# Attention on one Trainium2 core: the products of probabilities and values in four parts of 32 query rows instead of two of 64

**Profiler page.** How to read it: one execution, slowest core, us unless ns; L and a number is a source line. 1 busy time by engine, 2 the same in 40 slices (tenths; PEclk the granted TensorE clock), 3 DMA queues, 4 the chain that set the end, 5 groups by cost and what they waited for, 6 DMA issues and landing times. The chain is left out here.

```text
span 2403.4 us, 47018 instructions
## 1 busy us (share of the span) xinstructions
PE 2344.8 (98%) x15904; PEld 2133.4 (89%) x15904; DVE 1508.3 (63%) x3759; ACT 1129.5 (47%) x2678; POOL 1068.1 (44%) x1201
## 2 busy tenths in 40 slices
PE   7999999999999999999999999799999999999997
PEld 6899999999999988988989998689999999999996
DVE  7777777777777764555555555645555555555555
ACT  5665656565656654555555555522222222222222
POOL 4866666666666740222222222323333433333434
PEclk9999999999999999999999999999999999999999
DMA  4111111111111122222222222321111111111110
GB/s 156 52 46 53 45 53 45 53 45 53 45 53 45 50 69 64 67 67 67 66 65 65 65 64 67 100 92 53 40 40 52 48 44 52 39 39 56 46 44 27
DMA packets 107162, 137.68 MB, mean 57 GB/s; under 512 B 12448, under 2 KB 103840, under 8 KB 107040
## 3 DMA queue, kind: packets, MB, share of 16 engines
q1 hardware_dynamic: 107040, 136.04, 17.9%
HBM read 98.25 MB, written 37.75 MB: 57 GB/s over the span
## 5 line engine op out<-in xcount | busy, mean ns | idle before, releaser
L1744 ACT ACTIVATE c_hid<-c_p_f,c_b_col 128x512 f32<-128x512 f32 x192 | 132.4, 690 | 510.0 <-PE c_p_f L1883 504.1
L1790 DVE CAST c_hid_hi<-c_hid 128x512 fp32r<-128x512 f32 x192 | 103.8, 540 | 317.1 <-ACT c_hid L1744 317.1
L1900 PE MATMUL c_p_f<-c_w_hi,c_hid_hi 128*128 128x384 f32 x768 | 258.8, 337 | 4.3 <-DVE c_hid_lo L1792 4.3
L443 POOL TENSOR_TENSOR a_hlr_lo<-a_hlr,a_hlr_hi 128x384 fp32r<-128x384 f32 x256 | 257.0, 1026 | 12.4 <-ACT a_hlr_hi L572 12.4
L1901 PE MATMUL c_p_f<-c_w_lo,c_hid_hi 128*128 128x384 f32 x768 | 258.3, 336 | 0.0
L1902 PE MATMUL c_p_f<-c_w_hi,c_hid_lo 128*128 128x384 f32 x768 | 258.1, 336 | 0.0
L1881 PE MATMUL c_p_f<-c_xT_hi,k_w_hi 128*128 128x512 f32 x576 | 231.6, 402 | 1.2 <-DVE c_xT_lo L1776 1.2
L1692 POOL TENSOR_TENSOR c_r_rms<-c_mean_sq,k_exponent 128x1 f32<-128x1 f32 x64 | 49.2, 769 | 405.4 <-DVE c_mean_sq L1809 405.4
L1883 PE MATMUL c_p_f<-c_xT_hi,k_w_lo 128*128 128x512 f32 x576 | 227.6, 395 | 0.0
L1882 PE MATMUL c_p_f<-c_xT_lo,k_w_hi 128*128 128x512 f32 x576 | 226.5, 393 | 0.0
L450 POOL TENSOR_TENSOR a_rstd<-a_var,k_exponent 128x1 f32<-128x1 f32 x128 | 70.3, 550 | 257.0 <-ACT a_normed L579 255.9
(11 more groups left out here) (298 smaller groups left out, 7060.7 us busy)
## 6 DMA issues: line engine op xcount, KB each, us to landing
x_scratch<-k_x_out SPq DMA_DIRECT2D x128, 192.0 KB, 2.1
c_x_in<-x_scratch SPq DMA_DIRECT2D x32, 768.0 KB, 4.6
a_xT_in<-in_x_T_dram SPq DMA_DIRECT2D x64, 192.0 KB, 2.4
k_x_ring<-in_x_dram SPq DMA_DIRECT2D x64, 192.0 KB, 2.9
k_x_ring<-x_scratch SPq DMA_DIRECT2D x64, 192.0 KB, 2.5
b_x_res<-x_scratch SPq DMA_DIRECT2D x64, 192.0 KB, 2.8
out_dram<-c_o_out SPq DMA_DIRECT2D x64, 192.0 KB, 1.9
a_adj_in<-in_adj_dram SPq DMA_DIRECT2D x64, 64.0 KB, 1.8
```

The lines of the kernel that those rows point to most:

```text
L443: pool.tensor_tensor(hlr_lo[:, m, :], hlr[:, m, :], hlr_hi[:, m, :].bitcast(F32), ALU.subtract).then_inc(done, 1)
L1744: act.activation(hid[:, :], p_f1[par][:, :], ACT.Silu, bias=b1_col[:, f:f + 1]).then_inc(s_silu, 1)
L1790: dve.tensor_copy(hid_hi[par][:, :], hid[:, :]).then_inc(s_hid_hi, 1)
L1900: pe.matmul(p_f2[b][:, 0:D], hid_hi[par][:, c], w2_hi[:, f, :], start=(f == 0), stop=False)
```

**Old kernel.**

| what | value |
|---|---|
| median of 3 runs | 2401.21 us (2398.57 to 2405.3) |
| the profiled execution's own time | 2405.14 us |
| its span in the profile | 2403.4 us |
| TensorE matmuls (PE) busy | 2344.8 us, 98% |
| TensorE weight loads (PEld) busy | 2133.4 us, 89% |
| VectorE (DVE), ScalarE (ACT), GpSimd (POOL) busy | 63%, 47%, 44% |
| mean granted TensorE clock | 0.992 of full speed |

**Reference program.**

```python
def _L1_gnn_ref(x, attn_bias, ...):          # x: 64 x 128 x 384, attn_bias: 64 x 128 x 128
    q = split_heads(x @ wq + bq)             # 8 heads of 48
    k = split_heads(x @ wk + bk)
    v = split_heads(x @ wv + bv)
    scores = jnp.einsum('bhqd,bhkd->bhqk', q, k) * scaling
    scores = scores + attn_bias[:, None, :, :]
    attn = jax.nn.softmax(scores, axis=-1)
    ctx = jnp.einsum('bhij,bhjd->bhid', attn, v)
    ctx = ctx.transpose(0, 2, 1, 3).reshape(b, n, d)
    x = _rmsnorm(x + ctx @ wo + bo, alpha1, gamma1)
    ff = jax.nn.silu(x @ w1 + b1) @ w2 + b2
    return _rmsnorm(x + ff, alpha2, gamma2)
```

**Patch.** Each product of a head (128 query rows) was issued as two calls, each with 64 query rows as weights and writing 64 partitions of `p_c`. It becomes four calls with 32 query rows each, writing 32 partitions each. The moving data of every call stay the 49 columns of `v_sb`. Nothing else changes.

```diff
                         for w in range(W):
                             for t in range(T):
                                 h = w * T + t
-                                for half in range(2):
-                                    r = slice(half * (S // 2), (half + 1) * (S // 2))
+                                for part in range(4):
+                                    r = slice(part * (S // 4), (part + 1) * (S // 4))
                                     mm = pe.matmul(p_c[r, h * VC:(h + 1) * VC], pT_sb[:, t, w, r], v_sb[j.slot][:, h, :],
                                                    start=True, stop=True)
                         mm.then_inc(s_c, 1)
```

**Effect.** Run time stayed within half a per cent, down by 0.19%.

The changed kernel takes 2398.41 us (median of 20 runs, 2393.23 to 2403.32) against 2402.24 us before (20 runs, 2398.57 to 2407.9). The ratio is 0.9981, with a 95% interval of 0.9974 to 0.9988: a gain of 4.6 us, or 2.9 to 6.2 us; the two medians alone differ by 3.8 us. The profiled execution took 2397.01 us.

A forecast was written before the change was run, and what follows sets the result against it. TensorE was taken to bound the attention's steps; 32 more records a step at 0.028 us gave 57 us over 64 steps, cut to 55 for waits of other engines, so 2456 us. The range spanned this and the 2401 us case; its limits are not given.

The forecast's parts named there:

- What it said first: Attention's steps: TensorE bounds them, matmuls busy 604.95 of 610 us, so the product's cost in a step is paid 64 times.
- The failed step: Product and scores in attention's steps: both advance at about 28 ns a record, read as an issue pace whatever the width.
- The term of +57 us: Product in attention's steps: 32 more records at 0.028 us add 0.90 us a step, 57 us over 64 steps.
- The way to the other side: Product: pace set by loading 64 columns or two tiles streaming; halves to 14 to 15 ns, 2401 us; no chance given.
- the pace below 14 ns: Product's records: a gain needs them to start less than 14 ns apart, for which the prediction said no row speaks.

**Why the prediction was wrong.**

The prediction expected 2456 us; the kernel took 2398.41 us, 0.19% less than before. What it said first was right in the main: TensorE bounds the attention's steps, and a change of the cost of the products of probabilities and values (below, the product) shows in every step, if not in full. The change added the records that it counted, from 2048 to 4096. What failed is the price of one.

**The failed step: a pace of 28 ns taken for an issue limit.** The prediction saw the scores (32 by 128 weights, 128 moving columns, four row tiles) and the product (128 by 64 weights, 49 moving columns, two column tiles) advance at nearly one pace, and concluded that a load with its matmul cannot be issued sooner, whatever its width. The trace after shows records of the product 11.2 ns apart, and with 25 moving columns they came 8.9 ns apart. There is no limit of 28 ns. The trace before, read record by record, shows it already, which the prediction did not look at: the product's records start in pairs, 6 to 7 ns apart, with 51 to 52 ns between pairs after the first, and the scores' in fours, 6 to 7 ns apart, with 91 to 92 ns between fours after the first. There are as many records in a group as tiles in use (a column tile is the part of the array's columns that a call's weights take, a row tile the same of its rows). If each record of a group goes to a tile of its own, a tile starts a record every 59 ns here and every 112 ns there, and 59 / 2 and 112 / 4 happened to give nearly one mean. The term of +57 us (32 more records of 28 ns in each of 64 steps) was in truth a gain: 64 records at 11.2 ns need less than 32 at 29.6, and the piece of a step fell from 1.07 to 0.85 us.

The Trainium skill has a floor of nearly that size for matmuls issued back to back, on the page "TensorE: Matmul & The Clock Gate", section "Back-to-back issue gap": some 60 cycles, about 25 ns, for 1 to 64 moving columns. Between records on different column tiles it does not hold in this case's traces, with 11.2 and 8.9 ns.

**The main cause of the measured outcome: four column tiles work side by side, and a record with half the weight columns holds its tile for a shorter time.** Three comparisons carry this.

- With the order of the same calls changed, so that eight in a row use one column tile, records came 37.5 ns apart instead of 11.2, the piece took 2.50 us instead of 0.85, and the kernel 2493.19 us. Records, widths and results were the same, so the concurrency of the tiles is worth over 90 us here. Along the one tile the single records start 42 to 48 ns apart; the mean of 37.5 comes from the three changes of tile, where records overlap.
- With two of the four parts left out of the changed kernel, the other two needed the same 0.84 us for half the records: 22.4 ns apart on two tiles, 11.2 on four. A record costs its tile 45 ns in both, as it does in a row on one tile.
- With two tiles and all 49 moving columns, 32 weight columns in place of 64 bring the pace from 29.6 to 22.4 ns. Cutting the moving columns from 49 to 25 with 64 weight columns leaves it at 29.1. So before the change the width of the weights, not streaming, set the pace: 59 ns for a record on its tile, against 45 with 32 columns. That it is their loading that takes the longer time is the likely reading, but was not shown by itself.

Going from two parts to four doubles the records, but it also doubles the tiles and cuts the tile's time for each from 59 to 45 ns. The first two cancel and the third is the gain: 45 / 59 is 0.76, and the piece fell to 0.85 / 1.07 = 0.79 of what it was.

That tiles take loads and matmuls at the same time is what the Trainium skill says on the page "TensorEngine Tiling (Array Packing)", section "Key Properties"; the traces agree, with 37.5 ns in a row on one tile against 11.2 ns over four.

**The way to the other side held the mechanism, but counted one of its two parts.** The prediction named it: if the pace is that of loading 64 columns, or of two tiles streaming side by side, then 32 columns and four tiles halve it to 14 to 15 ns and the time stays at 2401 us. It took the two for one halving, and they act together: narrower weights on two tiles bring 29.6 to 22.4 ns, and four tiles halve that to 11.2. This is the pace below 14 ns that, as the prediction said, a gain needs. That 2398.41 us lies so near to 2401 is in part luck, since not all of the shorter piece reached the time. The rows that the prediction used could not tell this way from the issue limit, as it said itself, and its range spanned both; but its forecast stood on the wrong side.

**No row that the prediction used spoke for a gain, and the gain is small because a new wait takes a part of it.** The piece got 0.22 us shorter, the steps only 0.14 to 0.15 us (9.08 to 8.93 and 11.15 to 11.01). In TensorE's order the transposes of the probabilities must not start before VectorE has read the scores of the same step. Before, that reading ended 0.26 us ahead of them. After, they start 0.06 us behind its end, 0.20 us sooner than before, and the block that waits lasts 1.09 us instead of 1.04. With 25 moving columns in the changed kernel the piece was another 0.17 us shorter; the transposes still started 2.68 us after the scores, 0.05 us behind VectorE's end, and the steps stayed at 8.95 and 10.99 us. This product is thus at the point where making it cheaper still is worth nothing until VectorE's two passes over the scores, 1.29 us together, end earlier or the transposes move.

**What stays open.** From the first step's scores to the last step's the profiled attention got 7.5 us shorter (612.4 to 604.9 us), and the profiled executions as a whole 8.1 us (2405.14 to 2397.01), but the medians of 20 runs differ by 3.8. The runs whose granted clock is known (20 after, and 13 before that were timed beside the experiments) say where most of the difference goes. At a mean granted clock of 0.994 five runs before spanned 2399.1 to 2401.4 us and three after 2391.5 to 2393.7; at 0.991 two before spanned 2405.0 and 2406.2 us and four after 2396.9 to 2399.3. At one clock the change is thus worth some 7.5 us, but the runs after had a mean clock of 0.9917 and those before 0.9932. Why the clock was lower after was not settled.

**What to carry to other kernels.**

When small matmuls on tiles advance at one mean pace, look at their single starts before calling it an issue limit. Here they came some 7 ns apart in groups of as many records as there were tiles, with a pause behind each group, and the mean pace was the time of a record on its tile divided by the tiles in turn: 59 / 2 before, 45 / 4 after, and 45 / 2 with half of the parts left out. Alternate the tiles from call to call; the same calls in a row on one tile took 2.50 us instead of 0.85. And before pricing a gain on the bounding engine, look how far ahead the next wait's releaser ends: of 0.26 us there 0.20 could be used, and the block that then had to wait lasted 0.05 longer, so that 0.22 us saved became 0.14 to 0.15.

**What was not expected of the hardware.**

Float32 records of 32 weight columns and 49 moving columns start 11.2 ns apart over four column tiles, and 8.9 ns apart with 25 moving columns, both as means over a step; with 49 columns the starts come in fours, 5 to 9 ns apart within a four. Leaving out half of the calls, and with them two of the four tiles, saved nothing: 0.84 us for 32 records against 0.85 for 64. The block of transposes lasts 1.09 us in 62 of the 64 steps after, where TensorE waits for VectorE in front of it, and 1.04 in 53 of the 64 steps before; with the calls in a row on one tile, when TensorE came to the block later, it lasted 1.04 us again in 63 of 64 steps. So the wait cost more than the idle time in front of the block.
